# Weights asked for ahead of the gates' store, groups 5 to 7 at other tiles, weight pieces and statistics by chunk

## The chip, the cores and the metric

One core of one Trainium2 chip runs the kernel. Its engines work in parallel, each through its own list of instructions in order, and wait for one another by semaphores: TensorE (PE, matmuls; PEld is its weight load), VectorE (DVE), ScalarE (ACT), GpSimd (POOL) and SyncE (SP), which issues transfers and computes nothing. The metric is device time in microseconds (us); lower is better.

## What is computed

The input x has 2 sequences of 2048 tokens of 256 values. Each token is normalised; an attention with a linear bias in the distance of key and query runs over the tokens before it; beside it a mixture of 8 experts, each with room for 512 tokens, makes a gate for the attention's result.

```python
x = L0_attn_x
xn = _layernorm(x, axis=-1)
s = _L0_attn_ref(xn, L0_attn_W_qk, L0_attn_W_v, L0_attn_alibi_slope)
g = _silu(_L0_ffn_ref(xn, L0_ffn_Wr, L0_ffn_W1, L0_ffn_W2))
x = x + s * g
return x
```

The attention is causal softmax((xn W_qk) xn' / 16 + slope (k - q)) (xn W_v'). The router takes for each token the expert with the largest of 8 logits (xn Wr) and the softmax value of it; the tokens of an expert take slots in their order, those past 512 are dropped; an expert computes relu(x W1) W2 with 1024 hidden units, and its rows go back to their tokens times that softmax value.

## The kernel before, in words

**Numbers as two halves.** Every matmul operand is split into a high and a low fp16 half, and a product is three matmuls (`product`, lines 1225 to 1227). So whatever PE takes in is first read by ACT, which writes the high half, and then by DVE, which writes the low half and needs the high one for it.

**Tiles, chunks and groups.** A tile is 128 query tokens; there are 32, numbered t, 16 to a sequence. Four tiles are a group, g from 0 to 7. The keys of a tile are taken in chunks of up to 512, one to four to a tile, written (t,c). Tiles 0 to 27 run first, then the eight experts, then tiles 28 to 31 (`REST` is 28, the last group 7 is `LATE`). The first products of tile 28 stand inside the last expert.

**One tile, step by step** (`tile` of each engine, steps c). PE computes the scores of the next tile's chunk c (`score`), the product with the values for the tile before (`values`) and the transposes of its own chunk (`turn`). DVE adds the bias to the scores and keeps a minimum of each chunk (line 887); after the last chunk a minimum over all (line 894) lets ACT make the exponentials (line 1121), and only then can PE begin the transposes of that tile. ACT and DVE read the transposes as halves pT_h (line 1127) and pT_l (line 903). Two banks hold scores and two hold transposes: scores of a chunk wait until DVE has read the chunk two before it, and transposes wait for pT_l of the chunk two before.

**One group.** SP loads x (`group_in`, line 450), once xg is free: normalised, and copied to the output and to `rows` by `group_out` (lines 441 and 442). DVE makes mean and variance (`norm_stats`, four bn_stats on line 739; `norm_var`), POOL the inverse root (`inverse`) and the normalised tile xn (`normed`, line 591), of which there is one buffer. `split` reads it into halves (ACT line 1095, DVE line 775), and SP turns these by four transposing transfers (`turn`, line 436). `units_after(t, c)` says which unit of a later group comes after which chunk: SPLIT, QRY (the queries), VAL (values and router logits, four a group) and RANK (place of each token in its expert, from `chosen`). After the last VAL, DVE picks the experts (`choose`, line 868 on), which waits for the slots of the group before (`slot_made`). POOL computes the slots (`route`, line 598 on) and scatters the rows (line 648). In POOL's list, normalising group g + 1 stands ahead of route(g), behind the scatter of group g - 1.

**Weights.** An expert's weights are 2 MB of fp32 in eight pieces of 512 columns. Each piece is scanned for its largest value (`largest`, line 929), the maxima go to HBM and come back to all partitions (`spread`, lines 424 and 426, for experts 0 and 1), `scale` makes the factor, and each piece is split into halves (ACT line 1133, DVE line 955). Expert 0's pieces run beside tiles 8 to 19 (`FIRST_MAX`, `FIRST_SCALE`, `FIRST_SPLIT`), expert 1's maxima beside tiles 22 to 27 (`SECOND_MAX`, load at `SECOND_LOAD`). In expert e the weights of e + 1 are split and those of e + 2 scanned; `next_weights` (line 471) loads those of e + 3 into the buffer just split.

**Experts.** PE alternates `up` and `down` over eight steps f; ACT writes the hidden layer (line 1139), then the gates with Silu (line 1212), which SP stores (`gates_out`, line 510). Silu and Exp lie in two function tables of ACT; a switch is an ACT_TABLE_LOAD, and a one-column activation on `warm` sets its place.

## Time and profile before

| | us |
|---|---|
| median of 3 runs | 475.07 |
| the runs | 473.78 to 475.19 |
| the profiled execution | 474.1 |
| its span, first to last instruction | 472.4 |
| its mean granted clock of PE | 0.986 of full speed |

| engine | busy us | share of the span |
|---|---|---|
| PE | 442.6 | 94% |
| PEld | 304.2 | 64% |
| DVE | 331.5 | 70% |
| ACT | 216.9 | 46% |
| POOL | 217.3 | 46% |

An engine is busy while one of its instructions runs; waiting, branching and issuing a transfer don't count. Views give, beside an instruction's or a group's time, how long its engine stood idle before it and what ended that ("<-"). The granted clock is that of PE, 1.00 for 2.4 GHz and 0.50 for 1.2 GHz. Times in a timeline count from the first instruction.

### The profile page before, as it was taken

The page shows a single profiled execution, that of the slowest core. Times are in us where ns is not written, and L with a number is a line of the kernel's source. Part 1 is how long each engine was busy: PE and PEld are TensorE (multiplying, and loading weights), DVE is VectorE, ACT ScalarE, POOL GpSimd, SP SyncE. Part 2 cuts the span into 40 slices and gives each one's busy share as a digit, 9 for nine tenths or more (in the row PEclk, how much of TensorE's full clock was granted, in tenths as well). Part 3 has the DMA queues.
Part 4 walks back from the last instruction along what each step waited for, and adds up shares of the span by engine and source line. Part 5 has one row for each costly group of instructions (what it writes and reads, how often), then busy time and mean ns, then how long its engine had stood idle before and what let it go on. Part 6 is the DMA issues. An engine that isn't in the chain of part 4 may idle for free.

```text
span 472.4 us, 8531 instructions
## 1 busy us (share of the span) xinstructions
PE 442.6 (94%) x3138; PEld 304.2 (64%) x3138; DVE 331.5 (70%) x876; ACT 216.9 (46%) x401; POOL 217.3 (46%) x354
## 2 busy tenths in 40 slices
PE   5787999999999878989999998999999999998997
PEld 2454677676767755747776665666766667575776
DVE  4879586888677759677755978796877786434554
ACT  1443354454444544434453555554545546337441
POOL 5106654424160372815500465758485756646610
PEclk9989799999999999989999999999999999999999
DMA  6992824402410445721254569668595954131201
GB/s 218 337 347 68 209 85 125 144 1 68 152 63 1 128 142 134 269 45 48 84 93 110 175 236 247 224 178 266 148 310 147 287 110 139 58 116 56 67 11 35
DMA packets 68249, 67.10 MB, mean 142 GB/s; under 512 B 37231, under 2 KB 62076, under 8 KB 66160
## 3 DMA queue, kind: packets, MB, share of 16 engines
q1 hardware_dynamic: 57216, 44.45, 32.8%
q0 software_dynamic: 5824, 16.74, 11.5%
q10 hardware_dynamic: 5168, 5.37, 3.5%
q8 instruction: 25, 0.41, 0.3%
q14 instruction: 16, 0.13, 0.1%
HBM read 31.33 MB, written 28.58 MB: 127 GB/s over the span
## 4 chain that ended last, share of the span: by engine, by line
PE 65%; DVE 13%; ACT 6%; DMA 6%; POOL 5%; issue 4%; SPq 0%; DVEq 0%; POOLq 0%; ACTq 0%
PE bank L1225 16%; PE bank L1227 15%; PE bank L1226 15%; PE bank L1310 5%; PE bank L1313 4%; PE bank L1295 4%; PE bank L1312 4%; DMA raw<-in_w_e 4%; POOL xn L591 2%; DVE sc L887 2%; ACT sc L1121 2%; DVE pT_l L903 2%; POOL slots L648 1%; DMA sc<-in_w_r 1%; DVE xnr L775 1%
## 5 line engine op out<-in xcount | busy, mean ns | idle before, releaser
L903 DVE SCALAR_TENSOR_TENSOR pT_l<-bank,pT_h 128x512 f16<-128x512 f32 (+2 forms) x80 | 48.6, 608 | 41.4 <-ACT pT_h L1127 40.0
L1127 ACT ACTIVATE pT_h<-bank 128x512 f16<-128x512 f32 (+2 forms) x80 | 42.1, 529 | 75.9 <-PE bank L1295 75.4
L1310 PE MATMUL bank<-v_h,pT_h 128*128 128x257 f16 x272 | 75.8, 279 | 0.6 <-DVE pT_l L903 0.6
L1313 PE MATMUL bank<-v_h,pT_l 128*128 128x257 f16 x272 | 75.3, 277 | 0.0
L1312 PE MATMUL bank<-v_l,pT_h 128*128 128x256 f16 x272 | 74.9, 275 | 0.0
L1139 ACT ACTIVATE hid_h<-bank 128x512 f16<-128x512 f32 x64 | 38.0, 594 | 74.0 <-PE bank L1227 73.8
L1225 PE MATMUL bank<-w_h,hid_h 128*128 128x256 f16 x256 | 69.8, 273 | 0.0
L1226 PE MATMUL bank<-w_l,hid_h 128*128 128x256 f16 x256 | 69.8, 273 | 0.0
L1227 PE MATMUL bank<-w_h,hid_l 128*128 128x256 f16 x256 | 69.8, 273 | 0.0
L973 DVE SCALAR_TENSOR_TENSOR hid_l<-bank,hid_h 128x512 f16<-128x512 f32 x64 | 43.9, 685 | 34.9 <-ACT hid_h L1139 34.8
L1225 PE MATMUL bank<-xT,qT_h 128*128 128x512 f16 (+3 forms) x160 | 55.6, 350 | 7.7 <-DVE cmin L887 6.2
L887 DVE CUSTOM_DVE_ANT_0 sc<-bank,bias,score_mul 128x512 f32<-128x512 f32 (+2 forms) x80 | 53.0, 663 | 5.2 <-PE bank L1227 5.2
L1227 PE MATMUL bank<-xT,qT_l 128*128 128x512 f16 (+3 forms) x160 | 55.9, 352 | 0.0
L1226 PE MATMUL bank<-xT,qT_h 128*128 128x512 f16 (+3 forms) x160 | 55.7, 351 | 0.0
L1121 ACT ACTIVATE sc<-sc,rmin 128x512 f32<-128x512 f32 (+2 forms) x72 | 43.4, 659 | 25.3 <-DVE rmin L894 25.3
L1225 PE MATMUL bank<-xeT,w_h 128*128 128x512 f16 x128 | 48.6, 380 | 1.7 <-DVE hid_l L973 1.6
L1295 PE MATMUL bank<-ident,sc 128*128 128x128 f32 x272 | 43.5, 276 | 5.5 <-ACT sc L1121 2.9
L1227 PE MATMUL bank<-xeT,w_l 128*128 128x512 f16 x128 | 48.5, 379 | 0.0
L1226 PE MATMUL bank<-xeT,w_h 128*128 128x512 f16 x128 | 48.5, 379 | 0.0
L1295 PEld LDWEIGHTS bank<-ident,sc 128*128 128x128 f32 x272 | 32.2, 142 | 8.9 <-ACT sc L1121 4.0
L1310 PEld LDWEIGHTS bank<-v_h,pT_h 128*128 128x128 f16 x272 | 26.8, 99 | 11.1 <-DVE pT_l L903 1.8
L955 DVE SCALAR_TENSOR_TENSOR w_l<-raw,wup,w_h 128x512 f16<-128x512 f32 x40 | 29.2, 745 | 6.6 <-ACT w_h L1133 6.6
(178 smaller groups left out, 882.3 us busy)
## 6 DMA issues: line engine op xcount, KB each, us to landing
raw<-in_w_e SPq DMA_DIRECT2D x5, 2048.0 KB, 10.3
sc<-in_w_e SPq DMA_DIRECT2D x3, 2048.0 KB, 8.9
slots<-empty ACTq DMA_DIRECT2D x1, 4224.0 KB, 26.5
gates<-gate SPq DMA_DIRECT2D x8, 512.0 KB, 3.4
out<-xg SPq DMA_DIRECT2D x7, 512.0 KB, 3.6
rows<-xg SPq DMA_DIRECT2D x7, 512.0 KB, 4.1
rows<-so SPq DMA_DIRECT2D x7, 512.0 KB, 5.1
xg<-in_x SPq DMA_DIRECT2D x6, 512.0 KB, 4.3
```

The source lines that it names most:

```text
L887: last = v.tensor_tensor_reduce(sc[:, k, c * GTOK:c * GTOK + w], score_bank(t, n)[:, 0:w], bias[:, lo:lo + w], score_mul[:, 0:1], 3e38, AL ...
L903: v.scalar_tensor_tensor(pT_l[:, t % 2, cols], tr_ps[n % 2][:, 0:w], P_UP, pT_h[:, t % 2, cols], ALU.mult, ALU.subtract).then_inc(pT_lo, 1)
L973: v.scalar_tensor_tensor(hid_l[:, f % HB, :], sc_ps[f % 2][:, :], 0.0, hid_h[:, f % HB, :], ALU.max, ALU.subtract).then_inc(h_lo, 1)
L1121: a_.activation(sc[:, k, cols], sc[:, k, cols], ACT.Exp, bias=least(t), scale=-1.0).then_inc(exp_made, 1)
L1127: a_.activation(pT_h[:, t % 2, c * GTOK:c * GTOK + w], tr_ps[n % 2][:, 0:w], ACT.Copy, scale=P_UP).then_inc(pT_hi, 1)
L1225: pe.matmul(ps, a_h, b_h, start=first, stop=False, skip_group_check=shared)
L1226: pe.matmul(ps, a_h, b_l, start=False, stop=False, skip_group_check=shared)
L1227: return pe.matmul(ps, a_l, b_h, start=False, stop=last, skip_group_check=shared)
L1295: last = pe.transpose(tr_ps[n % 2][:, q * P:(q + 1) * P], sc[:, t % 2, col:col + P], ident[:, :])
L1310: pe.matmul(pv_ps[t % 2][:, 0:D + 1], pT_h[:, t % 2, rows_], v_h[:, at, q, 0:D + 1], start=kb == 0, stop=False)
L1312: pe.matmul(pv_ps[t % 2][:, 0:D], pT_h[:, t % 2, rows_], v_l[:, at, q, :], start=False, stop=False)
L1313: last = pe.matmul(pv_ps[t % 2][:, 0:D + 1], pT_l[:, t % 2, rows_], v_h[:, at, q, 0:D + 1], start=False, stop=kb == t % NT)
```

## The change

SP asks for the weights of expert e + 3 and the rows of e + 2 ahead of storing the gates of e, and loads x of the last group in expert 6. Group 5 is split at tile 13 (14 before), group 6 at the first chunk of tile 15 (17), group 7 at the first chunk of tile 20 (21). POOL normalises groups 5, 6 and 7 in a row ahead of route(4); the statistics of groups 5, 6 and 7 move to tiles 11, 13 and 14 (12, 15 and 19), and SP copies out group 5 and loads group 7's x at tile 13. RANK of tiles 3 and 19 follows their last chunk. Statistics and weight pieces no longer stand together at a tile's end but one or so after each chunk (`between`, `part`); `scale` for expert 0 follows chunk 1 of tile 12, and its eight pieces are split in tiles 13 to 15 instead of 12 to 19, so its buffer is loaded again at tile 16. In the last expert the four score products of tile 28 stand in steps 0 and 1, its exponentials in steps 2 and 3 between two table loads, and the table load for the last tiles follows chunk 1 of tile 28.

```diff
@@ -231,7 +231,7 @@
         wall = gate.rearrange("p j d -> p (j d)")[:, 0:2 * P]
         back = [[backs[:, j, :] for j in range(SJ)],
                 [xg[j // 2].rearrange("p g d -> p (g d)")[:, j % 2 * 2 * D:(j % 2 + 1) * 2 * D] for j in range(SJ)]]
-        warm = sb("warm", [P, 3])
+        warm = sb("warm", [P, 4])
 
         bank = [ctx.enter_context(nc.psum_tensor(f"bank{k}", [P, 512], F32)) for k in range(8)]
         sc_ps, tr_ps, pv_ps, aux = bank[0:2], bank[2:4], bank[4:6], bank[6:8]
@@ -367,27 +367,31 @@
             elif j == 0:
                 mine = [QRY, QRY + 1] * last
             else:
-                mine = [[VAL, VAL + 1], [VAL + 2, VAL + 3], [RANK]][j - 1] * first
-            at, when = (1, last) if t // GT == NG else (GT - 2, last)
-            later = [(g + 1, SPLIT)] * (j == at and when and g + 1 < LATE)
-
-            end = {REST - 7: [SPLIT] * last,
+                mine = [[VAL, VAL + 1], [VAL + 2, VAL + 3], [RANK]][j - 1] * (last if t % NT == GT - 1 else first)
+            later = [(n, SPLIT) for n in SPLIT_TILE if (t, c) == (SPLIT_TILE[n], 0 if n == NG + 2 else len(steps(t)) - 1)]
+
+            end = {REST - 8: [SPLIT] * first,
                    REST - 5: [VAL, VAL + 1] * last,
                    REST - 4: [VAL + 2, VAL + 3] * first + [RANK] * last,
                    REST - 2: [QRY, QRY + 1] * last}.get(t, [])
             return late + [(g, n) for n in mine] + later + [(LATE, n) for n in end]
 
 
-        FIRST_MAX, FIRST_SCALE, FIRST_SPLIT = (8, 9, 10, 11), 12, tuple(range(12, 20))
-        SECOND_MAX = (22, 23, 24, 25, 25, 26, 26, 27)
-        SECOND_LOAD = 20
+        SPLIT_TILE = {2: 2, 3: 6, 4: 10, 5: 13, 6: 15}
+        STATS_TILE = {0: 2, 4: 3, 8: 4, 11: 5, 13: 6, 14: 7}
+        FIRST_MAX, FIRST_SCALE, FIRST_SPLIT = (8, 8, 9, 9, 10, 10, 11, 11), 12, (13, 13, 13, 14, 14, 14, 15, 15)
+        SECOND_MAX = (23, 24, 25, 25, 25, 26, 26, 27)
+        SECOND_LOAD = 16
         FIRST_ROWS = REST - 2
 
-        def share(tiles, t):
-
-            n = 2 * PIECES // len(tiles)
-            at = [k for k in range(len(tiles)) if tiles[k] == t]
-            return range(at[0] * n, (at[-1] + 1) * n) if at else ()
+        def part(n, t, c):
+
+            return [k for k in range(n) if k * len(steps(t)) // n == c]
+
+        def share(tiles, t, c):
+
+            at = [q for q in range(2 * PIECES) if tiles[q] == t]
+            return [at[k] for k in part(len(at), t, c)]
 
         def piece(q):
             return q // PIECES, slice(q % PIECES * PIECE, (q % PIECES + 1) * PIECE)
@@ -476,17 +480,19 @@
             sp.dma_start(raw[:, :, :], w_k[0]).then_inc(w_in[1], 16)
             for t in range(REST):
                 g = t // GT
-                if t % GT == 0 and g + 1 < LATE:
+                if t % GT == 0 and g + 1 < LATE and g + 1 != NG + 1:
                     group_out(g + 1)
                 if t % GT == 1:
-                    if g + 3 < GROUPS:
+                    if g + 1 <= NG:
                         group_in(g + 1)
                     if g:
                         group_s(g - 1)
-                if t % GT == GT - 2 and g + 2 < LATE:
-                    turn(g + 2)
-                if t == REST - 7:
-                    turn(LATE)
+                if t == SPLIT_TILE[NG + 1]:
+                    group_out(NG + 1)
+                    group_in(NG + 1)
+                for n in (*SPLIT_TILE, LATE):
+                    if t == SPLIT_TILE.get(n, REST - 8):
+                        turn(n)
                 if t == FIRST_SCALE - 1:
                     spread(0)
                 if t == SECOND_LOAD:
@@ -510,14 +516,14 @@
                 sp.dma_start(gates_e[e], gate[:, :, :]).then_inc(gates_put, 16)
 
             for e in range(E):
-                gates_out(e)
-                if e == 0:
-                    sp.wait_ge(xn_lo, parts_to(LATE, GT - 1))
-                    sp.dma_start(last_in[:, :, :], x_g[LATE]).then_inc(last_x, 16)
                 if e + 3 < E:
                     next_weights(e + 3)
                 if e + 2 < E:
                     next_rows(e + 2)
+                if e == E - 2:
+                    sp.wait_ge(xn_lo, parts_to(LATE, GT - 1))
+                    sp.dma_start(last_in[:, :, :], x_g[LATE]).then_inc(last_x, 16)
+                gates_out(e)
 
             for j in range(GT):
                 if j < 2:
@@ -628,9 +634,13 @@
                 k = g % NX
                 if g == 0:
                     inverse(2)
-                elif 3 <= g + 1 < GROUPS:
+                elif 3 <= g + 1 <= NG + 1:
                     inverse(g + 1)
                     normed(g + 1)
+                if g == NG:
+                    for n in (NG + 2, NG + 3):
+                        inverse(n)
+                        normed(n)
 
                 pool.wait_ge(xn_lo, parts_to(g, GT - 1))
 
@@ -734,10 +744,12 @@
 
             def norm_stats(g, tiles):
                 k = g % 2
-                dve.wait_ge(x_in[k], (g // 2 + 1) * 16)
+                if 0 in tiles:
+                    dve.wait_ge(x_in[k], (g // 2 + 1) * 16)
                 for j in tiles:
                     last = v.bn_stats(stats[:, j, :], xg[k][:, j, :])
-                step(last)
+                if tiles:
+                    step(last)
 
             def norm_var(g):
                 if g >= 2:
@@ -1004,6 +1016,24 @@
                         finish(t - 1)
                     for g, n in units_after(t, c):
                         unit(g, n)
+                    between(t, c)
+
+            def between(t, c):
+
+                if t in STATS_TILE:
+                    norm_stats(STATS_TILE[t], part(GT, t, c))
+                    if last_step(t, c):
+                        norm_var(STATS_TILE[t])
+                for q in share(FIRST_MAX, t, c):
+                    dve.wait_ge(w_in[1], 16)
+                    largest(raw, q)
+                if (t, c) == (FIRST_SCALE, 1):
+                    scale(0, 0)
+                for q in share(FIRST_SPLIT, t, c):
+                    split_low(raw, 0, 0, q)
+                for q in share(SECOND_MAX, t, c):
+                    dve.wait_ge(w_in[1], 32)
+                    largest(raw, q)
 
             for t in range(REST):
                 tile(t)
@@ -1011,26 +1041,6 @@
                 if t == 1:
                     for j in range(GT):
                         normed(2, j)
-                if t % GT == 0 and t // GT + 2 < LATE and t // GT != NG:
-                    norm_stats(t // GT + 2, range(GT))
-                    norm_var(t // GT + 2)
-                if t == NT - 1:
-                    norm_stats(NG + 2, range(GT))
-                    norm_var(NG + 2)
-                if t == REST - 2 * GT - 1:
-                    norm_stats(LATE, range(GT))
-                    norm_var(LATE)
-
-                for q in share(FIRST_MAX, t):
-                    dve.wait_ge(w_in[1], 16)
-                    largest(raw, q)
-                if t == FIRST_SCALE:
-                    scale(0, 0)
-                for q in share(FIRST_SPLIT, t):
-                    split_low(raw, 0, 0, q)
-                for q in share(SECOND_MAX, t):
-                    dve.wait_ge(w_in[1], 32)
-                    largest(raw, q)
             hidden(0, 0)
             finish(REST - 1)
             hidden(1, 1)
@@ -1041,8 +1051,9 @@
                 for f in range(NF):
                     if more or f + LEAD < NF:
                         hidden(e * NF + f + LEAD, f + LEAD)
-                    if not more and f < chunks(REST):
-                        score(REST, f)
+                    if not more and f < 2:
+                        score(REST, 2 * f)
+                        score(REST, 2 * f + 1)
                     if f == 2:
                         take_rows(e)
                     if more:
@@ -1169,19 +1180,21 @@
                 for c in steps(t):
                     if c < chunks(t):
                         high(t, c)
+                    if (t, c) == (REST, 1):
+                        a_.activation(warm[:, 3:4], empty[:, 0:1], ACT.Exp)
 
                     ahead = min(coming(t), 2) if last_step(t, c) and (c or t % GT != 1) else 0
                     if ahead:
                         probs(t + 1, range(ahead))
                     for g, n in units_after(t, c):
                         unit(g, n)
+                    for q in share(FIRST_SPLIT, t, c):
+                        split_high(raw, 0, 0, q)
                 if ahead < coming(t):
                     probs(t + 1, range(ahead, coming(t)))
 
             for t in range(REST):
                 tile(t)
-                for q in share(FIRST_SPLIT, t):
-                    split_high(raw, 0, 0, q)
 
             act.wait_ge(consts_made, 1)
             a_.activation(warm[:, 0:1], empty[:, 0:1], ACT.Silu)
@@ -1193,13 +1206,16 @@
                 for f in range(NF):
                     if more or f + LEAD < NF:
                         hidden(e * NF + f + LEAD, f + LEAD)
+                    if not more and f == 1:
+                        a_.activation(warm[:, 1:2], empty[:, 0:1], ACT.Exp)
+                    if not more and f in (2, 3):
+                        probs(REST, range(2 * f - 4, 2 * f - 2))
+                    if not more and f == 4:
+                        a_.activation(warm[:, 2:3], empty[:, 0:1], ACT.Silu)
                     if more:
                         for q in SPLIT_AT.get(f, ()):
                             split_high(wraw[o], e + 1, o, q)
 
-                if not more:
-                    probs(REST, range(chunks(REST)))
-                    a_.activation(warm[:, 1:2], empty[:, 0:1], ACT.Silu)
                 act.wait_ge(idx_made, e + 1)
                 if e:
 
@@ -1213,7 +1229,6 @@
 
             for e in range(E):
                 expert(e)
-            a_.activation(warm[:, 2:3], empty[:, 0:1], ACT.Exp)
             for t in range(REST, TILES):
                 tile(t)
 
@@ -1412,11 +1427,12 @@
                         up(e, f + LEAD, k)
                     elif more:
                         up(e + 1, f + LEAD - NF, o)
-                    if not more and f < chunks(REST):
+                    if not more and f < 2:
                         if f == 0:
 
                             pe.wait_ge(w_scaled, E)
-                        score(REST, f)
+                        score(REST, 2 * f)
+                        score(REST, 2 * f + 1)
                     if more or f < NF - LEAD:
                         down(e, f, k)
                     if more and e and f == 1:
```

## Rows read from the trace of the kernel before

**Rows 1.** The page's busy table: engine, busy us (share of the span), instructions

```profile
PE 442.6 (94%) x3138; PEld 304.2 (64%) x3138; DVE 331.5 (70%) x876; ACT 216.9 (46%) x401; POOL 217.3 (46%) x354
```

**Rows 2.** PE's waits, 100 to 220 us: total us, times, longest us

```profile
PE bank L1225 <- DVE cmin L887: 3.7, 3, 2.2
PE bank L1295 <- ACT sc L1121: 2.9, 3, 2.4
PE bank L1295 <- DVE pT_l L903: 1.2, 1, 1.2
PE bank L1262 <- DVE chosen L875: 1.1, 1, 1.1
```

**Rows 3.** Window: busy of PE, PEld, DVE, ACT, POOL, then clock, DMA share, GB/s

```profile
205.20:209.70 4.50, 4.36 (x18) 2.29 (x18) 4.22 (x19) 1.35 (x4) 0.00 (x0) 0.62 0.45 92
```

**Rows 4.** Experts: waits of PE, DVE; timelines of DVE, SP; landing of 471

```profile
PE bank L1225 <- DVE hid_l L973: 1.6, 2, 1.2
DVE pmax L929 <- DMA raw<-in_w_e: 3.3, 2, 2.0
359.56 1.40 DVE L955 SCALAR_TENSOR_TENSOR w_l<-raw,wup,w_h 128x512 f16<-128x512 f32 x2
362.57 0.51 SPq L471 DMA_DIRECT2D raw<-in_w_e  x1
DMA to landing us min/median/max: 8.6/8.9/10.7
```

**Rows 5.** Last tiles: PE's waits from 420 to 440 us, ACT's timeline

```profile
PE bank L1295 <- DVE pT_l L903: 1.3, 1, 1.3
PE bank L1225 <- DVE cmin L887: 0.4, 1, 0.4
422.77 0.60 ACT L1139 ACTIVATE hid_h<-bank 128x512 f16<-128x512 f32 x1 [2.01 <-PE bank L1227]
423.39 1.28 ACT L1121 ACT_TABLE_LOAD   x1
429.91 1.28 ACT L1216 ACT_TABLE_LOAD   x1
```

**Rows 6.** Who waited for whom in the whole run; POOL's timeline

```profile
ACT xnr L1095 <- POOL xn L591: 6.4, 2, 4.1
158.62 0.25 POOL L598 TENSOR_TENSOR place<-counts,taken 128x32 f32<-128x32 f32 x1 [19.71 <-DVE counts L859]
```

**Rows 7.** DVE's timeline in tiles 11 and 12; landing of lines 424 and 426

```profile
114.96 0.34 DVE L887 CUSTOM_DVE_ANT_0 sc<-bank,bias,score_mul 128x128 f32<-128x128 f32 x1
115.42 1.27 DVE L929 TENSOR_REDUCE pmax<-raw 128x1 f32<-128x512 f32 x2
128.76 1.40 DVE L739 BATCH_NORM_STATS2 stats<-xg 128x6 f32<-128x256 f32 x4
DMA to landing us min/median/max: 2.7/3.7/4.7
DMA to landing us min/median/max: 3.0/4.2/5.4
```

**Rows 8.** Windows of DVE's tiles 13, 14, columns as above; DVE's timeline

```profile
133.65:143.57 9.92, 9.35 (x71) 6.77 (x69) 7.22 (x22) 5.62 (x12) 5.17 (x6) 1.00 0.01 2
143.57:157.24 13.67, 13.67 (x118) 10.60 (x115) 10.15 (x30) 7.05 (x14) 0.00 (x0) 1.00 0.00 1
154.83 1.23 DVE L775 SCALAR_TENSOR_TENSOR backs<-xn,backs 128x1024 f16<-128x1024 f32 x1 [1.05 <-ACT backs L1095]
```

**Rows 9.** Lines 955 and 591: ns min/median/max, first and last start

```profile
L955 DVE SCALAR_TENSOR_TENSOR w_l<-sc,wup,w_h x24: 741/744/1284, 282.4 to 382.9; 128x512 f16<-128x512 f32 x24
L591 POOL TENSOR_SCALAR xn<-xg,mv,rstd x20: 1208/1212/1699, 62.7 to 200.7; 128x256 f32<-128x256 f32 x20
```

**Rows 10.** Landing of lines 442 and 450, all their transfers

```profile
DMA to landing us min/median/max: 4.0/4.1/16.5
DMA to landing us min/median/max: 3.5/4.3/8.5
```


## The prediction, made blind

> **What bounds the kernel now.** I read the page's busy table first. TensorE (PE) is busy for 94% of the span [rows 1], and the change alters none of its matmuls, so the most it can give is the time in which PE stands still or runs slowly. So the next view is PE's waits. Between 100 and 220 us they come to 3.7 + 2.9 + 1.2 + 1.1 = 8.9 us [rows 2]. The windows add that the granted clock was 0.62 of full speed (part of the stretch at 1.2, part at 2.4 GHz) from 205.2 to 209.7 us, just after the longest of these waits [rows 3]; that cost (1 - 0.62) x 4.5 = 1.7 us. In the experts PE waited 1.6 us in two places, both behind VectorE (DVE), which stood 2.0 + 1.3 us waiting for a weight load [rows 4]. In the last tiles PE waited 1.3 + 0.4 us [rows 5]. Gross, that is 8.9 + 1.7 + 1.6 + 1.7 = **13.9 us**, the ceiling. (Start-up waits before 50 us are not touched: the edits there move operations inside tiles 2 to 4, where split(2) on DVE still comes last.)
>
> **Experts.** next_weights(e+3) now stands ahead of gates_out(e) and waits only for the last low half of the previous weights. For expert 4 that half ended at 359.56 + 1.40 = 361.0, and the load was issued at 362.6 [rows 4]: 1.6 us of lead. It covers the 1.3 us wait alone. The 2.0 us wait, at expert 1, belongs to the load that took 10.7 us against a median of 8.9 [rows 4]; ahead of it stood the gates' store and the load of the last x tile, and both are now behind it. Lead and lighter queue give 1.6 to 3.4 us; I take the wait as gone. Gain **1.6**, bounds 0.8 to 1.6. Moved past: gates_out(e) now queues behind next_rows. ACT needs that store only at the next expert's gates, some 20 us on, so this costs nothing; it would cost if SP stood longer than about 8 us beyond the weights.
>
> **Last tiles.** Tile 28's scores move to expert 7's first two steps, its exponentials to steps 2 and 3, with the Exp and Silu table loads beside them. Before, ACT ran one load at 423.4, four exponentials, a second load, the gates, and a third load at 429.9 (1.28 us each) ahead of the first pT_h [rows 5]; that is why PE waited. The third load now follows pT_h of chunk 1. ACT's added work in each step is at most 1.5 us, and in each step it stood 2.0 us before 0.6 us of hidden layer [rows 5]: hidden. Cover gone, it would cost one load, 1.3 us. Gain **1.7**, bounds 0.4 to 2.0. The trace shows no gap between the load at 423.39 and the work that follows it 1.28 us later. The Trainium skill (ScalarE: Activation LUTs, What ACT_TABLE_LOAD costs) puts a switch at about 2.66 us with its drain. By that, the load inside tile 28 would delay tile 29's exponentials, and the gain would be an estimated 0.9 us less. The trace disagrees with it, and the sum stays as it is.
>
> **Groups 5 to 7: what leaves.** Before, POOL normalised groups 6 and 7 only after the scatters of groups 4 and 5; ACT waited 6.4 us for those two, and DVE and PE behind it [rows 6]. Now POOL makes 5, 6 and 7 in a row ahead of route(4). Normalising takes 4 x 1.21 us a group [rows 9]. Split(6) moves to tile 15 and needs xn(6), which is there some 8 us after split(5) (those 4.8 and short operations ahead of them); tile 14, with 13.7 us in its stretch [rows 8], lies between, so it is ready. RANK at tile 19 moves behind one more chunk, which removes its wait for `chosen`. Route(4) is pushed back from 158.6 [rows 6] to about 167; choose(5), which waits for it, stands in tile 18, some 12 us of PE work further on, so it is covered. I expect all 8.9 + 1.7 us to go, less what follows.
>
> **What comes instead.** DVE takes on statistics, weight pieces and splits in tiles 11 to 15, where it has less room than later. I walked the engines' orders with the durations of the rows.
> 1. Tile 11. Two maxima pieces and four bn_stats no longer stand at the tile's end but inside it. After chunk 2 come one bn_stats (0.4), one piece (0.6) and the final maximum (some 0.2), ahead of score(12,3), which stood at 114.96 [rows 7]. Row maximum, exponential and first transposes of tile 12 follow it directly, so PE waits 1.2 us longer there. Cost 0.3 + 1.2 = **1.5**; bounds 0 to 2.
> 2. Tile 12. scale(0,0) moves from the tile's end to its second chunk and waits for the maxima to go out and come back, 2.7 to 4.7 plus 3.0 to 5.4 us [rows 7]. With the middle values they arrive near 124.2 against DVE's arrival at 122.7. DVE stands 1.5 us, and the query halves queued behind it let PE wait **0.5**; bounds 0 to 2.
> 3. Tiles 13 and 14. In DVE's stretch for them (133.65 to 157.24) it was busy 7.2 + 10.2 = 17.4 us, and PE 9.4 + 13.7 = 23.0 [rows 8]. The change adds the statistics of groups 6 and 7, 2 x (1.4 [rows 7] + some 0.55 for mean and variance), and four more weight pieces at 0.7: 3.9 + 2.8 = 6.7. That makes 24.1, and about 2.3 us of waits for ACT (the split's is 1.05 [rows 8]) can't all be filled. DVE falls back 3.4 us against PE. Two score banks hide less than two chunk steps of lag (23.0 / 8 = 2.9 us each), of which tiles 11 and 12 used most, so PE waits about 1.3 at score(15,3) and 1.7 at the transposes of tile 15. Cost **3.0**; bounds 0 (all filled) to 6.7 (nothing hidden).
> 4. Tile 15. Split(6) (1.2) and a piece stand before the low half of chunk 1. Cost **0.8**; bounds 0 to 2.
> 5. One contention. Of the x24 weight pieces one took 1284 ns where the median is 744, and one normalising operation on POOL took 1699 where the median is 1212 [rows 9]: each met an operation of the other engine. Pieces 3, 4, 6 and 7 now run while POOL normalises groups 6 and 7. They can lose 0 to 1.2 us each, 0 to 4.8 in all. I take **1.0**, nearest the row (two meetings at 0.54). The Trainium skill (SBUF — State Buffer, Terms) says that VectorE and GpSimd share a port pair, that an instruction holds it to its end and the loser waits in full; by that the four pieces would lose about half an operation each, an estimated 2.4 us. The trace agrees for one of 24 pieces of that buffer.
>
> Sum of the new waits: 1.5 + 0.5 + 3.0 + 0.8 + 1.0 = 6.8. These sit ahead of tile 16, where DVE loses the same work, so nothing is paid twice. The second weight load moves from tile 20 to 16 and runs where nothing waits for its bandwidth (bounds 0 to 0.5); the second maxima are spread over tiles with room: nothing.
>
> Net 13.9 - 6.8 = **7.1 us**. The profiled run took 474.1 us (span 472.4 and 1.7 around it), which gives **467.0**. The median of the runs shown is 475.07, 1.0 above, inside their spread of 1.4; I stay with the profiled run.
>
> **Rivals.**
> A. DVE keeps up: the spread-out pieces slip into its waits for ACT, and items 3 to 5 cost nearly nothing. For it: DVE waits for pT_h in nearly every chunk. Against: 24.1 against 23.0. New waits of about 2 us: 474.1 - 13.9 + 2 = 462.2. Chance 0.16.
> B. The port decides: all four pieces wait a whole POOL operation, 4.8 instead of 1.0: 470.8. For it: POOL's four operations stand back to back. Against: it takes the worst phase each time. Chance 0.09.
> C. The weights come no earlier, because SP stands at another wait in that order: 1.6 not gained, 468.6. For it: 1.6 us of lead is little. Against: the waits ahead of the load are met earlier in the expert. Chance 0.04.
> D. Slower: DVE stands in tile 13 for x of group 6. Its first bn_stats now comes in the tile's first chunk, in order, ahead of all else, and that load is issued behind the maxima, the copies of group 4 and their landing. With the medians 4.1 and 4.3 [rows 10], it lands near 130; DVE gets there near 134. It decides from 4 us of slip on, and at 11 the whole gain is gone. With the longest landings of the trace, 16.5 and 8.5 [rows 10], it would land near 146: 12 us lost, 479. Against: those two stood in the start-up, when the slots' clearing and the first weights were in flight. Chance 0.04.
>
> **How the numbers follow.** Forecast 467.0, chance 0.67. Its own range goes by items 1 to 5 with 3.4 to 10.2 us of new waits: 463.6 to 470.4; a stretch at the lower clock set off by the new waits (1.7 us, as now) lies within it. To hold 8 in 10 I reach into A and stop short of B and D: **462.0 to 470.5**, leaving out D, B and a part of A, under 0.2. About 0.3% (1.4 us) is what a measurement of this kernel can tell from no change. Faster by more: the forecast, A, C and nearly all of B, 0.92; within it 0.04; slower 0.04.
>
> **What would show it.** PE's waits of 2.4, 2.2 and 1.1 us between 170 and 210 gone, and with them the stretch at lower clock; the weight load issued ahead of the gates' store and no DVE wait on it; the table load between pT_h of chunks 1 and 2 of tile 28 and no PE wait there. Right on the cost: PE waiting at the first transposes of tiles 12 and 15 and at score(15,3), DVE near fully busy over tiles 13 and 14. Wrong if PE is gapless in tiles 11 to 16 (A), if weight pieces of over 1.2 us stand in tiles 14 and 15 (B), if the load still waits (C), or if bn_stats in tile 13 waits for a DMA (D).

## The result, and the profile after

The changed kernel takes 465.29 us, median of 10 runs (464.54 to 467.1), against 474.96 us for the kernel before in the same comparison: a ratio of **0.9812**, 95% interval 0.9789 to 0.9835 (the ratio is that of the mean times, not of the medians). Two executions stand far apart from their neighbours and are left out of the ratios below: 579.14 us of pieces_in_tile_16, at a granted clock of 0.75, and 481.51 us of the kernel before, beside group_7_late. The profiled execution of the changed kernel took 465.06 us with a span of 463.3, against 474.1 and 472.4: 9.0 us less, where 7.1 were forecast.

The page's busy table of the kernel after answers to [rows 1]:

```profile
PE 436.9 (94%) x3138; PEld 302.2 (65%) x3138; DVE 330.8 (71%) x876; ACT 217.5 (47%) x402; POOL 216.7 (47%) x354
```

The share of PE is the same 94% of a shorter span, and this table tells nothing of the cause. The waits do. Line numbers are those of each kernel: L899, L1132, L1240 and L1310 of the changed kernel are L887, L1121, L1225 and L1295 of the kernel before. First PE's waits from 100 to 220 us (total us, times, longest), then, from PE's timeline, the instructions in front of which it waited, with the two ahead of the first:

```profile
PE bank L1310 <- ACT sc L1132: 3.0, 2, 1.6
PE bank L1240 <- DVE cmin L899: 1.7, 2, 1.4
PE bank L1310 <- DVE pT_l L915: 0.6, 1, 0.6
PE bank L1240 <- DVE qT_l L859: 0.4, 1, 0.4
```

```profile
115.98 0.27 PE L1327 MATMUL bank<-v_l,pT_h 128*128 128x256 f16 x1
116.09 0.27 PE L1328 MATMUL bank<-v_h,pT_l 128*128 128x257 f16 x1
117.93 0.66 PE L1310 MATMUL bank<-ident,sc 128*128 128x128 f32 x4 [1.57 <-ACT sc L1132]
...
131.53 0.29 PE L1240 MATMUL bank<-wvr_h,xT 128*128 128x264 f16 x1 [0.42 <-DVE qT_l L859]
...
152.64 0.39 PE L1240 MATMUL bank<-xT,qT_h 128*128 128x512 f16 x1 [1.35 <-DVE cmin L899]
158.37 0.66 PE L1310 MATMUL bank<-ident,sc 128*128 128x128 f32 x4 [1.43 <-ACT sc L1132]
...
164.35 0.63 PE L1310 MATMUL bank<-ident,sc 128*128 128x128 f32 x4 [0.61 <-DVE pT_l L915]
```

These are PE's longer waits between 170 and 210 us in the kernel before:

```profile
176.54 0.55 PE L1295 MATMUL bank<-ident,sc 128*128 128x128 f32 x3 [2.43 <-ACT sc L1121]
182.22 0.18 PE L1262 MATMUL bank<-chosen,before 128*128 128x32 f16 x1 [1.07 <-DVE chosen L875]
183.82 0.39 PE L1225 MATMUL bank<-xT,qT_h 128*128 128x512 f16 x1 [0.90 <-DVE cmin L887]
205.21 0.38 PE L1225 MATMUL bank<-xT,qT_h 128*128 128x512 f16 x1 [2.18 <-DVE cmin L887]
```

They are gone but for 0.3 us at 183, and of the 5.7 us that PE now waits, 5.4 stand ahead of tile 16: the first transposes of tile 12 (1.57), the value product behind the query halves (0.42), score(15,3) (1.35), and the transposes of tile 15 (1.43, 0.61). The window of [rows 3] and DVE's second window of [rows 8], in the kernel after (busy of PE, PEld, DVE, ACT, POOL, then clock, DMA share, GB/s):

```profile
205.20:209.70 4.50, 4.50 (x46) 3.57 (x45) 2.76 (x8) 1.31 (x3) 1.70 (x8) 1.00 0.02 4
```

```profile
143.57:157.24 13.67, 12.00 (x92) 8.47 (x90) 12.05 (x35) 6.76 (x14) 6.70 (x9) 1.00 0.09 18
```

The clock was full where it had been 0.62, and in tiles 14 and 15 DVE is now the busier of the two, 12.05 us of 13.67 where it had 10.15, while PE fell from 13.67 to 12.00.

In the experts and in tile 28 the view of PE's waits (240 to 420 and 410 to 440 us) has no line left. SyncE's timeline and the landing of its weight loads answer to [rows 4], ScalarE's timeline to [rows 5]:

```profile
270.39 0.38 SPq L475 DMA_DIRECT2D raw<-in_w_e  x1
270.89 0.39 SPq L468 DMA_DIRECT2D enote<-slots  x1
271.34 8.18 SPq L469 DMA_TRANSPOSE xeT<-slots  x1
279.56 0.58 SPq L516 DMA_DIRECT2D gates<-gate  x1
```

```profile
DMA to landing us min/median/max: 7.6/7.7/9.3
```

```profile
413.98 1.28 ACT L1214 ACT_TABLE_LOAD   x1
415.28 0.20 ACT L1214 ACTIVATE warm<-empty 128x1 f32<-128x1 f32 x1
...
423.37 0.60 ACT L1138 ACTIVATE pT_h<-bank 128x512 f16<-128x512 f32 x1 [1.14 <-PE bank L1310]
423.98 1.28 ACT L1184 ACT_TABLE_LOAD   x1
425.27 0.20 ACT L1184 ACTIVATE warm<-empty 128x1 f32<-128x1 f32 x1
425.38 0.76 ACT L1138 ACTIVATE pT_h<-bank 128x512 f16<-128x512 f32 x2
```

The weights are asked for 9.2 us ahead of the gates' store and land in at most 9.3 us (10.7 before). The table load stands between pT_h of chunks 1 and 2 and is followed by the next operation, which starts 1.29 us after the load did.

### The profile page after: what moved, and what is told of

It reads as the page before. It is cut to its first block, busy times and chain, and to the rows that moved or that the text cites. A ratio compares the mean times of both kernels' runs of the same rounds, so it can differ in the third digit from the quotient of the medians.

```text
span 463.3 us, 8544 instructions
## 1 busy us (share of the span) xinstructions
PE 436.9 (94%) x3138; PEld 302.2 (65%) x3138; DVE 330.8 (71%) x876; ACT 217.5 (47%) x402; POOL 216.7 (47%) x354
## 4 chain that ended last, share of the span: by engine, by line
PE 77%; DVE 12%; ACT 3%; DMA 3%; issue 2%; SPq 1%; DVEq 0%
PE bank L1240 19%; PE bank L1242 19%; PE bank L1241 19%; PE bank L1325 5%; PE bank L1328 5%; PE bank L1327 5%; PE bank L1310 5%; DVE sc L899 2%; DVE pT_l L915 2%; DMA sc<-in_w_r 1%; ACT sc L1132 1%; DVE stats L750 1%; SPq L440 1%; DMA gate<-tops 1%; DVE xnr L787 1%
## 5 line engine op out<-in xcount | busy, mean ns | idle before, releaser
L1328 PE MATMUL bank<-v_h,pT_l 128*128 128x257 f16 x272 | 74.3, 273 | 0.0
L1327 PE MATMUL bank<-v_l,pT_h 128*128 128x256 f16 x272 | 73.9, 272 | 0.0
L1240 PE MATMUL bank<-w_h,hid_h 128*128 128x256 f16 x256 | 69.8, 273 | 0.0
L1240 PE MATMUL bank<-xT,qT_h 128*128 128x512 f16 (+3 forms) x160 | 55.6, 350 | 5.7 <-DVE cmin L899 4.2
L1132 ACT ACTIVATE sc<-sc,rmin 128x512 f32<-128x512 f32 (+2 forms) x72 | 43.6, 659 | 31.1 <-DVE rmin L906 31.0
L899 DVE CUSTOM_DVE_ANT_0 sc<-bank,bias,score_mul 128x512 f32<-128x512 f32 (+2 forms) x80 | 53.0, 664 | 5.7 <-PE bank L1242 5.6
L1240 PE MATMUL bank<-xeT,w_h 128*128 128x512 f16 x128 | 48.6, 379 | 0.0
L1310 PE MATMUL bank<-ident,sc 128*128 128x128 f32 x272 | 43.0, 274 | 3.6 <-ACT sc L1132 3.0
L1310 PEld LDWEIGHTS bank<-ident,sc 128*128 128x128 f32 x272 | 32.0, 140 | 6.3 <-ACT sc L1132 3.7
L582 POOL TENSOR_TENSOR rec<-var,power 128x4 f32<-128x4 f32 x8 | 8.3, 1037 | 58.1 <-DVE var L761 58.1
L1325 PEld LDWEIGHTS bank<-v_h,pT_h 128*128 128x128 f16 x272 | 26.5, 98 | 10.7 <-DVE pT_l L915 1.6
```

The source lines that it names most:

```text
L899: last = v.tensor_tensor_reduce(sc[:, k, c * GTOK:c * GTOK + w], score_bank(t, n)[:, 0:w], bias[:, lo:lo + w], score_mul[:, 0:1], 3e38, AL ...
L1132: a_.activation(sc[:, k, cols], sc[:, k, cols], ACT.Exp, bias=least(t), scale=-1.0).then_inc(exp_made, 1)
L1240: pe.matmul(ps, a_h, b_h, start=first, stop=False, skip_group_check=shared)
L1310: last = pe.transpose(tr_ps[n % 2][:, q * P:(q + 1) * P], sc[:, t % 2, col:col + P], ident[:, :])
L1325: pe.matmul(pv_ps[t % 2][:, 0:D + 1], pT_h[:, t % 2, rows_], v_h[:, at, q, 0:D + 1], start=kb == 0, stop=False)
L1327: pe.matmul(pv_ps[t % 2][:, 0:D], pT_h[:, t % 2, rows_], v_l[:, at, q, :], start=False, stop=False)
```

## A table of stages

The time of a kernel's single executions varies by more than some of the edits are worth, mostly ahead of tile 11. So each trace was also cut at four marks: the start of tile 11's first minimum on DVE, PE's first product with expert rows, the end of its last one, and the end of the last instruction that computes, on any engine (2.1 us of the span lie behind it). In the two traces of the changed kernel, the first and the last line of the upper part, three of the four stages repeat to 0.1 us:

```
us                        to tile 11   to experts   experts   last tiles
changed                      96.7        145.9       173.3      45.3
before                       97.1        150.0       175.7      47.6
only_sync_order              98.7        149.9       173.7      47.5
only_last_tile               98.9        150.0       176.8      45.3
only_groups                  98.6        146.0       176.9      49.2
pieces_at_tile_end           98.8        147.1       173.6      45.3
changed_again                96.3        145.9       173.3      45.2

pieces_at_lighter_tiles      96.4        145.1       173.3      45.3
maxima_earlier               98.6        144.6       173.3      45.3
lighter_and_earlier          96.3        143.8       173.3      45.3
group_7_late                 97.9        149.9       173.3      45.3
rank_first                   96.5        145.9       173.3      45.3
pieces_still_later           96.3        143.8       173.3      45.3
pieces_in_tile_16            98.1        143.0       173.3      45.3
```

By it the change brought 4.1 us between tile 11 and the experts, 2.4 in the experts, 2.3 in the last tiles and 0.4 in front: 9.2. One thing the table hides: its first mark is DVE's, and the change moves DVE's work around it. Counted by PE, from tile 8's first transposes to those of tile 11, both kernels take 28.2 us; from there to the experts it is 140.6 us before (106.45 to 247.05) and 135.8 in the changed kernel (106.83 to 242.61). So the part with the groups brought 4.8 us, all of it behind tile 11's first transposes, and the time in front of them is 0.4 us longer: 4.8 + 2.4 + 2.3 - 0.4 = 9.1.

## The experiments

**The three parts, each by itself.** Two were put alone into the kernel before; for the third, these two were undone in the changed kernel.

```diff
             for e in range(E):
-                gates_out(e)
-                if e == 0:
+                if e + 3 < E:
+                    next_weights(e + 3)
+                if e + 2 < E:
+                    next_rows(e + 2)
+                if e == E - 2:
                     sp.wait_ge(xn_lo, parts_to(LATE, GT - 1))
                     sp.dma_start(last_in[:, :, :], x_g[LATE]).then_inc(last_x, 16)
-                if e + 3 < E:
-                    next_weights(e + 3)
-                if e + 2 < E:
-                    next_rows(e + 2)
+                gates_out(e)
```

> The kernel before with SyncE's order in the experts as the only edit (weights and rows ahead of the gates' store, the last x at expert 6). Theory: the weights land before the vector engine wants its maxima, so the waits of its first piece of each expert on the weights (3.3 us in two cases) and TensorE's waits for hid_l behind them (1.6 us) go: 1.6 us less, ratio 0.9966. Rival (the weights come no earlier): the load still waits for the tables of the expert before, 0 us, ratio 1.000, and the waits of before stand.

Measured: ratio 0.9905 (0.9871 to 0.994). The experts took 2.0 us less, and the two stages beside them stayed within 0.1 us. In the experts PE has no wait, and DVE's waits for weights, 3.3 us in [rows 4], are down to one line:

```profile
DVE pmax L929 <- DMA sc<-in_w_e: 0.8, 1, 0.8
```

The weights' order does what it says; that they come no earlier is out.

```diff
-                    if not more and f < chunks(REST):
-                        score(REST, f)
+                    if not more and f < 2:
+                        score(REST, 2 * f)
+                        score(REST, 2 * f + 1)
...
+                    if not more and f == 1:
+                        a_.activation(warm[:, 1:2], empty[:, 0:1], ACT.Exp)
+                    if not more and f in (2, 3):
+                        probs(REST, range(2 * f - 4, 2 * f - 2))
+                    if not more and f == 4:
+                        a_.activation(warm[:, 2:3], empty[:, 0:1], ACT.Silu)
...
+                    if (t, c) == (REST, 1):
+                        a_.activation(warm[:, 3:4], empty[:, 0:1], ACT.Exp)
```

> The kernel before with the edits around tile 28 as the only ones (its scores two to a step in the last expert's steps 0 and 1, its exps in steps 2 and 3, ScalarE's table loads at other places). Theory: TensorE's waits of 1.3 us for pT_l and 0.4 us for cmin between 405 and 440 us go: 1.7 us less, ratio 0.9964; bounds 0.4 to 2.0 us. Rival (each change of ScalarE's tables costs a drain beside the 1.28 us of its row, and the added pair stands on the path): 0.8 us less, ratio 0.998.

Measured: ratio 0.9913 (0.9882 to 0.9945). The last tiles took 2.3 us less, without a wait of PE from 420 to 445 us, but the experts 1.1 more. There the late weights stand as before, and PE waits at two places:

```profile
PE bank L1230 <- DVE hid_l L973: 1.2, 1, 1.2
PE bank L1230 <- DVE w_l L955: 0.8, 1, 0.8
```

That is not this edit's work alone, for only_groups, without it, has 176.9 us there. Both were traced in another comparison than the kernel before, and why they take 1.1 to 1.2 us more than it was not isolated; their loads take no longer (8.7 to 10.8 us from issue to landing, 8.6 to 10.7 before). So with the old order of SyncE the experts vary from 175.7 to 176.9 us; with the new order all the kernels that have it stand at 173.3 to 173.7.

> The changed kernel with SyncE's order in the experts and the edits around tile 28 put back to those of before, so that only the part with groups 5 to 7, the pieces and the statistics stands. Theory, from the trace of the changed kernel: TensorE's waits between 100 and 220 us 5.7 us, 3.2 less than before, the stretch of low clock at 203 us gone (1.7): 4.9 us less, ratio 0.990; with the one record fewer of low clock at 45 us as well 5.7 us, 0.988. Rival (the parts aren't additive: this part's gain was used up elsewhere and the weights' order carries more than 1.6): 3 us or less, ratio 0.994.

Measured: ratio 0.9843 (0.9805 to 0.9881). From tile 11 to the experts it takes 4.0 us less in the table and, counted by PE, 135.8 us as the changed kernel does: 4.8 less, where 4.9 were expected. Its trace is of an execution of 474.53 us, 4.5 above its median, so the rest of this trace is not its usual course: its experts took 176.9 us, with 2.8 us of waits of the kind just shown, and its last tiles 1.6 more than those before, all of it one stretch at half clock:

```profile
433.60:437.00 3.40, 3.40 (x12) 1.57 (x11) 1.81 (x7) 2.34 (x4) 2.63 (x4) 0.50 0.21 77
```

By the stages the parts nearly add up: 4.8 + 2.0 + 2.3 = 9.1, where the whole change has 4.8 + 2.4 + 2.3 = 9.5 behind tile 11's first transposes. The ratios do not: each of the three lies below the expected one (0.9966, 0.9964, 0.990), outside its interval, and together they come to 0.95 + 0.87 + 1.57 = 3.4% against 2.2% for the whole change on another chip (changed_again). The kernel before had 477.4 us as its median on the chip of the single parts; why it is slower there was not traced.

> The changed kernel once more, on the chip of the next three kernels. Theory: 0.981 of the kernel before, as on the first chip (0.979 to 0.984). Rival (the chip of the runs of single parts holds the kernel before up by about 2 us that no edit needs to remove): 0.977 or less on such a chip.

Measured: 0.9777 (0.9727 to 0.9828), 465.86 us, nearer to the rival's 0.977 than to the theory's 0.981. The changed kernel itself repeats within 0.6 us from chip to chip; the kernel before, 474.96 in the first comparison, had 476.23 here. Below, this run is what its three neighbours on the chip are held against.

**Order in a tile, or choice of tiles?** All statistics and pieces of a tile at its last step, at the same tiles:

```diff
         def part(n, t, c):
-            return [k for k in range(n) if k * len(steps(t)) // n == c]
+            return list(range(n)) if last_step(t, c) else []
```

> The changed kernel with the statistics and the pieces of a tile all at the tile's last step again, at the same tiles. Theory (the clumps on VectorE ahead of a score's minimum make the waits): about 2 to 3 us slower than the changed kernel, 467.5 us, ratio 0.986, with TensorE's waits for cmin back at the starts of tiles 9 to 16 and one clump of four statistics and three pieces (about 3.6 us) in tiles 13 and 14. Rival (the other tiles and the load in all of tiles 13 to 15 decide, not the order in a tile): within 0.5 us of the changed kernel, ratio 0.980 to 0.982.

Measured: 0.9814 (0.9779 to 0.9849), 468.84 us. Counted by PE, from tile 11's first transposes to the experts, it takes 137.7 us, 1.9 more than the changed kernel: the lower end of the theory. The main path is not the clump itself. The last maxima piece comes at the end of tile 11, so the maxima are spread later, and DVE stands longer in front of scale (DVE's timeline, first of the changed kernel, then of this one):

```profile
124.20 0.42 DVE L956 TENSOR_REDUCE wtop<-gate 128x2 f32<-128x256 f32 x1 [1.20 <-DMA gate<-tops]
```

```profile
127.66 0.42 DVE L956 TENSOR_REDUCE wtop<-gate 128x2 f32<-128x256 f32 x1 [4.53 <-DMA gate<-tops]
```

PE then waits 1.94 us for the next minimum, at 130 us, and 1.17 for the query halves at 134; the 1.57 us at tile 12's first transposes is down to 0.33.

**Which group carries the gain.** Group 7 alone put back:

```diff
-            end = {REST - 8: [SPLIT] * first,
+            end = {REST - 7: [SPLIT] * last,
...
-        STATS_TILE = {0: 2, 4: 3, 8: 4, 11: 5, 13: 6, 14: 7}
+        STATS_TILE = {0: 2, 4: 3, 8: 4, 11: 5, 13: 6, 19: 7}
...
-                if g == NG:
-                    for n in (NG + 2, NG + 3):
-                        inverse(n)
-                        normed(n)
+                if g in (NG, NG + 2):
+                    n = NG + 2 if g == NG else NG + 3
+                    inverse(n)
+                    normed(n)
```

(SyncE's turn of group 7 goes back to tile 21 with it.)

> The changed kernel with group 7 put back: its statistics at tile 19, its splits and transposes at tile 21, its normalising on GpSimd behind group 5's tables; groups 5 and 6 stay where the change has them. Theory (group 7's work in tiles 19 to 22 made the 2.2 us wait for the minimum at 203 us, and the stretch of low clock followed that wait): the wait and the low clock come back (2.2 and 1.7), while the statistics of tile 14 leave and with them at most the 1.35 us of the wait there: 2.5 us slower than the changed kernel, ratio 0.983. Rival (the low clock is not tied to that wait): 0 to 1 us slower, ratio 0.978 to 0.980, no record of low clock near 200 us.

Measured: 0.9888 (0.9856 to 0.9919), 470.33 us; rank_first, beside it on the same chip, has 464.89. From tile 11 to the experts it takes 149.9 us, 4.0 more than the changed kernel (counted by PE as above 139.7, where the kernel before has 140.6). The theory's two effects are there, one behind the other (timelines of POOL, DVE and PE, then the window of the low clock):

```profile
197.74 4.84 POOL L597 TENSOR_SCALAR xn<-xg,mv,rstd 128x256 f32<-128x256 f32 x4
203.89 1.23 DVE L787 SCALAR_TENSOR_TENSOR xnr<-xn,xnr 128x1024 f16<-128x1024 f32 x1 [5.26 <-ACT xnr L1106]
205.93 0.38 PE L1240 MATMUL bank<-xT,qT_h 128*128 128x512 f16 x1 [2.15 <-DVE cmin L899]
```

```profile
206.60:210.00 3.40, 3.40 (x15) 1.93 (x14) 3.16 (x16) 0.93 (x3) 0.00 (x0) 0.50 0.51 104
```

GpSimd normalises late, DVE stands 5.26 us in front of its split with the next minimum queued behind it, PE stands 2.15 us, and right after that the clock is at half for 3.4 us. In exchange the two waits of tiles 14 and 15 fell by only 1.0 us (1.09 and 0.69 in place of 1.35 and 1.43), while one of 0.46 at 187 us came up and the one for the query halves grew by 0.2: 2.15 + 1.7 + 0.46 + 0.2 - 1.0 = 3.5 of the 4.0 us, where 2.5 was expected. The edit moves group 7's statistics, normalising and split together; what holds PE up is the split behind the late normalising. Put back on top of the rest of the change, group 7 takes away 4.0 of the 4.8 us that the groups' part brought.

```diff
-                mine = [[VAL, VAL + 1], [VAL + 2, VAL + 3], [RANK]][j - 1] * (last if t % NT == GT - 1 else first)
+                mine = [[VAL, VAL + 1], [VAL + 2, VAL + 3], [RANK]][j - 1] * first
```

> The changed kernel with the counting matmuls of tile 19 at the tile's first step again (one word of the change undone). Theory: TensorE's wait of 1.07 us for the chosen mask at 181 us in the kernel before comes back for 0.31 us of the changed kernel's at 183 us: 0.8 us slower, ratio 0.9795. Rival (the earlier groups alone already bring the mask in time): 0 us.

Measured: 0.9771 (0.974 to 0.9802); 145.9 us from tile 11 to the experts, as with the edit. The rival holds: moving the counting matmuls brought nothing. The wait for `chosen` in [rows 2] left with the earlier groups.

**What the new waits are made of.** The first expert's pieces were placed in other tiles, and its maxima one piece earlier. First the pieces:

```diff
-        FIRST_MAX, FIRST_SCALE, FIRST_SPLIT = (8, 8, 9, 9, 10, 10, 11, 11), 12, (13, 13, 13, 14, 14, 14, 15, 15)
+        FIRST_MAX, FIRST_SCALE, FIRST_SPLIT = (8, 8, 9, 9, 10, 10, 11, 11), 12, (13, 13, 14, 14, 16, 16, 17, 17)
...
-        SECOND_LOAD = 16
+        SECOND_LOAD = 18
```

> The changed kernel with the split pieces of the first expert at tiles 13, 14, 16 and 17, two each, and the second expert's load behind tile 17. Theory (VectorE's load in tiles 13 to 15 makes TensorE's waits of 1.35, 1.43 and 0.61 us between 152 and 165 us): they fall to 1 us together, 2.4 us less than the changed kernel, ratio 0.976. Rival 1 (VectorE's work in tiles 16 and 17 is late too, for there the chunks are short): a new wait of 1 to 2 us at the scores of tiles 17 and 18, 0.4 to 1.4 us less, ratio 0.979. Rival 2 (the shared port: the four late pieces now run beside GpSimd's normalising of group 7): a piece up to 1.28 us in place of 0.74, and GpSimd's normalising 6 us or more in place of 4.9; 0 to 1 us less.

Measured: 0.9756 (0.9704 to 0.9807), 1.3 us below changed_again by the medians, 0.8 by the stages. The 0.61 us is gone and 1.43 fell to 0.95, but score(15,3) waits 1.34 as before, and a new wait of 0.24 stands at 177 us. The theory's 2.4 us was missed: only one of tile 14's three pieces had left it, and its first wait stayed. The size is the one that both rivals allowed, but neither cause is there: the new wait is 0.24 us and not 1 to 2 (rival 1), and no piece took over 0.76 us nor GpSimd's normalising of group 7 over 4.83 (rival 2; more on the port below).

The maxima:

```diff
-        FIRST_MAX, FIRST_SCALE, FIRST_SPLIT = (8, 8, 9, 9, 10, 10, 11, 11), 12, (13, 13, 13, 14, 14, 14, 15, 15)
+        FIRST_MAX, FIRST_SCALE, FIRST_SPLIT = (8, 8, 9, 9, 10, 10, 10, 11), 12, (13, 13, 13, 14, 14, 14, 15, 15)
```

> The changed kernel with one of the two maxima pieces of tile 11 put to tile 10 (three there) and the last one at tile 11's first step. Theory (the statistics, the piece and the final maxima ahead of the last minimum of tile 12 make TensorE's wait of 1.57 us at 118 us; scale waits for the spread maxima 1.2 us): the wait falls to 0.7 or less and the maxima are spread 5 us earlier, 0.9 us less than the changed kernel, ratio 0.979. Rival (tile 10's third piece makes the same wait one tile earlier): 0 us, ratio 0.981.

Measured: 0.9741 (0.9691 to 0.9792), 2.0 us below changed_again by the medians, 1.3 by the stages. The wait at tile 12's first transposes fell from 1.57 to 0.14, while a wait of 0.50 for a minimum came up at 116 us; scale no longer waits for the spread maxima (no wait in front of it), and with that the 0.42 us for the query halves is gone too. Items 1 and 2 of the prediction have the cause that it named.

Both edits:

```diff
+        FIRST_MAX, FIRST_SCALE, FIRST_SPLIT = (8, 8, 9, 9, 10, 10, 10, 11), 12, (13, 13, 14, 14, 16, 16, 17, 17)
...
+        SECOND_LOAD = 18
```

> Both of the two edits together on the changed kernel. Theory: the sum, 3.3 us less than the changed kernel, ratio 0.974, the lowest of all. Rival (one of the two gives nothing): the ratio of the better one alone.

Measured: **0.9717** (0.9667 to 0.9766), 462.65 us: 2.1 us less than changed_again by the stages, the sum of the two (0.8 + 1.3), where 3.3 was expected. It beats both kernels.

Against that version, no piece in tiles 14 and 15:

```diff
+        FIRST_MAX, FIRST_SCALE, FIRST_SPLIT = (8, 8, 9, 9, 10, 10, 10, 11), 12, (13, 13, 16, 16, 17, 17, 18, 18)
...
+        SECOND_LOAD = 19
```

> The version with earlier maxima, and its pieces at tiles 13, 16, 17 and 18, two each (none in tiles 14 and 15), the second expert's load behind tile 18. Theory (the two pieces of tile 14 make most of the waits of 1.35 and 0.96 us at 151 and 155 us): these fall to 0.7 us together, 1.5 us less than with the pieces at 13, 14, 16, 17: ratio 0.9685. Rival (the choosing of group 5, its split and the statistics of group 7 make them without the pieces): the 1.35 us stays, 0 to 0.5 us less, ratio 0.971.

Measured: 0.9736 (0.9704 to 0.9768), 462.76 us, by the stages no better than lighter_and_earlier. Here the waits of tile 14 did fall, from 1.35 and 0.96 to 0.69 and 0.29, so the two pieces in that tile make more than half of them; but the pieces in tile 18 came between the choosing of group 5 and a minimum (DVE's timeline, then PE's):

```profile
179.04 1.38 DVE L967 SCALAR_TENSOR_TENSOR w_l<-raw,wup,w_h 128x512 f16<-128x512 f32 x2
```

```profile
181.15 0.39 PE L1240 MATMUL bank<-xT,qT_h 128*128 128x512 f16 x1 [1.65 <-DVE cmin L899]
```

The wait of 1.65 us, 0.32 with the other placing, took the gain back.

And none in tile 18, three in tile 16:

```diff
+        FIRST_MAX, FIRST_SCALE, FIRST_SPLIT = (8, 8, 9, 9, 10, 10, 10, 11), 12, (13, 13, 15, 16, 16, 16, 17, 17)
...
+        SECOND_LOAD = 18
```

> The version with earlier maxima, and its pieces at tiles 13 (two), 15 (one), 16 (three, in a tile of four steps) and 17 (two), the second expert's load behind tile 17. Theory (a piece costs TensorE time only where VectorE has no slack in that tile): tile 14's waits stay at 0.69 and 0.29 us as with the pieces still later, and the 1.65 us at 179 us does not come, so 1.3 us less than with the pieces at 13, 14, 16, 17: 461.3 us, ratio 0.970. Rival (three pieces in tile 16 run beside GpSimd's normalising of group 7 and VectorE's split of group 6, and hold up the turn there): a new wait of about 1.3 us at 157 to 165 us, ratio 0.972 to 0.973.

Measured: 0.9695 (0.9654 to 0.9736). From tile 11 to the experts 143.0 us, the shortest of all, 0.8 less than lighter_and_earlier, where 1.3 was expected: tile 14's waits stay at 0.68 and 0.29, the 1.65 did not come, and the piece left in tile 15 brought the 0.61 of the changed kernel back.

**The port.** Item 5 of the prediction priced pieces beside GpSimd's normalising. Three placings put pieces at different moments beside the normalising of group 7. In each fence GpSimd's four operations (some 1.2 us each) and the pieces near them, from both timelines, for the changed kernel, pieces_in_tile_16 and pieces_at_lighter_tiles:

```profile
162.86 0.74 DVE L967 SCALAR_TENSOR_TENSOR w_l<-raw,wup,w_h 128x512 f16<-128x512 f32 x1
163.12 5.70 POOL L597 TENSOR_SCALAR xn<-xg,mv,rstd 128x256 f32<-128x256 f32 x4 [1.25 <-DVE xnr L787]
164.72 0.76 DVE L967 SCALAR_TENSOR_TENSOR w_l<-raw,wup,w_h 128x512 f16<-128x512 f32 x1
```

```profile
160.90 0.74 DVE L967 SCALAR_TENSOR_TENSOR w_l<-raw,wup,w_h 128x512 f16<-128x512 f32 x1
161.16 5.19 POOL L597 TENSOR_SCALAR xn<-xg,mv,rstd 128x256 f32<-128x256 f32 x4 [1.25 <-DVE xnr L787]
166.06 2.08 DVE L967 SCALAR_TENSOR_TENSOR w_l<-raw,wup,w_h 128x512 f16<-128x512 f32 x3 [0.19 <-ACT w_h L1144]
```

```profile
162.16 4.83 POOL L597 TENSOR_SCALAR xn<-xg,mv,rstd 128x256 f32<-128x256 f32 x4 [1.25 <-DVE xnr L787]
166.41 1.41 DVE L967 SCALAR_TENSOR_TENSOR w_l<-raw,wup,w_h 128x512 f16<-128x512 f32 x2 [0.20 <-ACT w_h L1144]
```

GpSimd took 5.70, 5.19 and 4.83 us with two, one and no piece at the very start of one of its operations (those of the changed kernel began at 163.12, 164.69, 166.40 and 167.60), and every piece took 0.74 to 0.76 us. So such a meeting costs 0.36 to 0.51 us, and here it fell on GpSimd, which nobody waits for at that point. The pieces at 166.06 and 166.41 began 0.93 and 0.64 us into the last operation and cost neither side anything: the moment decides, not the count.

## Why the prediction was right and where it missed

**What leaves.** The 8.9 us in the attention tiles, but for 0.3, and the 1.7 us of low clock left, as forecast. The step that named GpSimd's late normalising as the root holds for group 7: group_7_late brings the wait, the low clock and the 4.0 us back. Group 6 was not put back by itself. The step that gave RANK's move a share does not: rank_first loses nothing.

**Items 1 to 4** hold in place and nearly in size: 1.57 for 1.5, 0.42 for 0.5, 1.35 + 1.43 = 2.78 for 3.0, 0.61 for 0.8, together 5.4 for 5.8. scale's own wait was 1.20 us for 1.5. The causes of items 1 and 2 are shown by maxima_earlier. For items 3 and 4, moving pieces away from tiles 14 and 15 takes the 0.61 and more than half of the other 2.78; group_7_late, which takes the statistics out of tile 14 and leaves the pieces, has 1.78 there in place of 2.78. What the split and the choosing cost was not taken apart.

**Item 5 is the step that failed**: 1.0 us of PE's time for DVE's pieces at the port, where it cost PE nothing. Its place was right for group 7, but the loser was GpSimd, its 0.86 us (5.70 - 4.84) were hidden, and the pieces beside group 6's normalising, begun 0.60 and 0.56 us into an operation (151.16 and 153.55 us), cost next to nothing: that group's four operations took 1.22 to 1.24 us each.

**Two gains were too small.** The experts gave 2.4 us for 1.6, the last tiles 2.3 for 1.7, both outside their bounds. They had been read as the sum of the waits shown. But a wait counts from the end of the instruction before it, and PE's instructions overlap. In the fence above, the two starts ahead of the wait lie 0.11 us apart, and the next comes 1.84 us later: 1.73 us lost, where 1.57 is shown. In the same way the two waits of the experts, 1.24 and 0.40, lost 1.40 and 0.56, and those of tile 28, 1.34 and 0.37, lost 1.50 and 0.56. For the last of these, the same two instructions in the kernel before and in the changed one:

```profile
434.03 0.30 PE L1295 MATMUL bank<-ident,sc 128*128 128x128 f32 x1
434.70 0.38 PE L1225 MATMUL bank<-xT,qT_h 128*128 128x512 f16 x1 [0.37 <-DVE cmin L887]
```

```profile
425.55 0.27 PE L1310 MATMUL bank<-ident,sc 128*128 128x128 f32 x1
425.66 0.38 PE L1240 MATMUL bank<-xT,qT_h 128*128 128x512 f16 x1
```

0.67 us from start to start where the changed kernel has 0.11. Beside these, some starts of the kernel before come late by too little for the view of waits to list them: 0.20 and 0.17 us in the experts (at 292.06 and 384.22), 0.17 in three places of tile 28. With them the experts' loss is 2.3 and that of tile 28 is 2.2 us, and nothing larger than 0.1 us is left over in either stage. (only_sync_order gained 2.0 and not 2.3 because two starts in its first expert come 0.25 and 0.10 us late.)

The sum closes: against the forecast the groups' part gave 1.0 us more (4.8 for 3.8, as item 5 cost nothing), the experts 0.8 and the last tiles 0.6, while the time in front of tile 11's transposes grew by 0.4, whose cause was not traced: 2.0 in all, 9.1 for 7.1. The larger misses point the same way, so the forecast did not come out by errors that cancel.

**The rivals.** DVE did not keep up (A): 5.7 us of waits. The port did not decide (B): no piece of the changed kernel took over 0.76 us. The weights did come earlier (C). DVE did not stand for x of group 6 (D): its load landed at 130.35, and the first statistics in tile 13 follow without a wait:

```profile
134.29 0.42 DVE L750 BATCH_NORM_STATS2 stats<-xg 128x6 f32<-128x256 f32 x1
```

The Trainium skill's price of a table switch (ScalarE: Activation LUTs, What ACT_TABLE_LOAD costs), 2.66 us with its drain, does not show here either: the operation after each load in the fence above starts 1.29 us after the load did, and the last tiles gave more than forecast, not 0.9 less.

## What to carry to other kernels

When an engine runs in order, look for the operation that waits for a slow helper (here DVE's split behind GpSimd's normalising) and ask what is queued behind it: undoing the earlier place of group 7 alone took back 4.0 of the 4.8 us of the attention part, undoing the fine spreading of small pieces 1.9. Place added work by the slack of the engine in that tile, and put a piece whose result goes out over DMA and back (the maxima) as early as it can go. Price a wait of TensorE from start to start, not by the gap that the view shows, and compare small edits by stages of the trace, where 0.1 us is readable, when whole times vary by several us.

## What the runs showed of the hardware

- At the port shared by VectorE and GpSimd the moment of the meeting decided. A normalising operation of GpSimd takes 1.21 us. In these traces it took 1.24, 1.31, 1.58 and 1.70 us when a weight piece (0.75 us) was running as it began and had 0.15, 0.22, 0.48 and 0.59 us to go, and 1.72 when the piece began 0.04 us later; the pieces kept their time. (With two pieces in a row, in pieces_at_tile_end, it took 1.93.) In group_7_late one piece began 0.17 us into an operation, and there the piece lost (0.92 us). Pieces that began 0.56 us or more into an operation, as the two beside group 6's in the changed kernel, cost neither side over 0.02 us. In the kernel before a piece that began together with another GpSimd operation lost (1284 ns against 744 [rows 9]). The Trainium skill (SBUF — State Buffer, Terms) has the pair held for the full instruction and the loser blocked entirely. The losses of GpSimd agree with that, as they grow with what the piece had left to run; the pieces begun 0.56 us or more into an operation do not, as they were not held up.
- The stretch at half clock near 206 us stands in each of the four traces that have the 2.2 us wait before it (before, only_sync_order, only_last_tile, group_7_late) and in none of the ten that do not. The waits of 1.3 to 1.6 us between 117 and 160 us in the changed kernel were followed by none, a wait of 1.33 us at 430 in only_groups was, and a wait of 1.34 us at 431 us in the kernel before was not. only_sync_order has one more stretch, at 179 us, behind the wait of 2.4 us that the kernel before has there too, without one.
